# A graph attention kernel: gathered rows kept over 107 ring turns, source sums up to fourteen groups behind, and six of the last source copies on GpSimd

### What does this kernel compute?

```python
h = (xn @ W.T).reshape(n, H, D)                 # H = 8 heads, D = 32
h_src, h_dst = h[src], h[dst]
alpha = jnp.einsum('ehd,hd->eh', h_src, a_src) + jnp.einsum('ehd,hd->eh', h_dst, a_dst)
enc = jax.nn.relu(edge_attr @ edge_W.T + edge_b).reshape(-1, H, D)
alpha = alpha + jnp.sum(enc * h_dst, axis=-1)
alpha = jnp.where(alpha >= 0, alpha, 0.2 * alpha)
amax = jax.ops.segment_max(alpha, dst, num_segments=n)
ex = jnp.exp(alpha - amax[dst])
denom = jax.ops.segment_sum(ex, dst, num_segments=n)
out = jax.ops.segment_sum(h_src * (ex / jnp.maximum(denom[dst], 1e-10))[..., None], dst, num_segments=n)
```

### What does the change do?

`keep_turn` spreads the keeps with a factor of 107 in place of 104, so that the last one falls in turn 109 in place of 106. The buffers for sums that are not closed yet hold 14 groups in place of 11. Sets of groups 98 and later may stand up to four in a turn in place of two; of these twelve, GpSimd makes six (98, 100, ... 108), behind its last gather and the last keep, with a semaphore of its own. By the program's own lists the sets of groups 97 to 109 stood in turns 106 to 112 and now stand in turns 109 to 112.

```diff
--- before.py
+++ after.py
@@ -881,7 +881,7 @@
 
 def keep_turn(g):
 
-    return 2 + (g - EARLY) * 104 // (NG - 1 - EARLY) if g >= EARLY else 0
+    return 2 + (g - EARLY) * 107 // (NG - 1 - EARLY) if g >= EARLY else 0
 
 
 def spread_turns():
@@ -889,7 +889,7 @@
     turns = []
     for q in range(NQ):
         turn = max(q + 1, keep_turn(min(q, NG - 1)))
-        while turns.count(turn) >= 2:
+        while turns.count(turn) >= (2 if q < LATE else 4):
             turn += 1
         turns.append(turn)
     assert turns == sorted(turns) and max(t - q for q, t in enumerate(turns)) <= SPREAD - 2
@@ -927,7 +927,8 @@
     return values
 
 
-SPREAD = 11
+SPREAD = 14
+LATE = NG
 
 
 def mix_tile(fn):
@@ -960,6 +961,8 @@
         rows_in = gather_semaphores(c, R)
         rows_out = [sem(f"rows_out{s}") for s in range(R)]
         onehotT_ready, collected, spread = sem("onehotT_ready"), sem("collected"), sem("s_src_spread")
+        spread_late = sem("s_src_spread_late")
+        by_pool = lambda q: q >= LATE and (q - LATE) % 2 == 0
         enc_made, enc_ready, hdst_made, prod_ready = (
             sem("enc_made"), sem("enc_ready"), sem("hdst_made"), sem("eprod_ready"))
         ones_ready = sem("ones_ready")
@@ -1039,6 +1042,14 @@
                     pool.wait_ge(rows_out[n % R], 16 * (n // R))
                     pool.wait_ge(collected, n - R + 1)
                 gather_rows(nc, g, n % R, htab, src, msg, rows_in[n % R])
+            for q in range(LATE, NQ, 2):
+                tiles = load_tiles(nc, mybir.EngineType.Pool, tile_row, q)
+                pool.wait_ge(collected, NG - EARLY)
+                pool.wait_ge(sum_step, q - SPREAD + 1)
+                for k in range(QUAD):
+                    nc.gpsimd.tensor_copy(s_src[:, q % SPREAD, 2 * k:2 * k + 2, :].rearrange("p e h -> p (e h)"),
+                                          alpha[:, bass.ds((tiles[k] + AHEAD) * HEADS, 2 * HEADS)]
+                                          ).then_inc(spread_late, 1)
 
         @block.tensor
         def _(pe):
@@ -1144,7 +1155,7 @@
 
             def spread_s_src(T, s, i):
                 for q in range(NQ):
-                    if turns[q] == T:
+                    if turns[q] == T and not by_pool(q):
                         tiles = load_tiles(nc, mybir.EngineType.Activation, tile_row, q)
                         last = min(q, NG - 1)
                         if last >= EARLY:
@@ -1210,7 +1221,10 @@
                 for q in range(NQ):
                     if turns[q] + 2 == T:
                         dve.wait_ge(red_ready, QUAD * (q + 1))
-                        dve.wait_ge(spread, QUAD * (q + 1))
+                        late = sum(by_pool(n) for n in range(q + 1))
+                        dve.wait_ge(spread, QUAD * (q + 1 - late))
+                        if by_pool(q):
+                            dve.wait_ge(spread_late, QUAD * late)
                         r = red[:, q % SPREAD, :, :]
                         mine = alpha[:, q * TILES * HEADS:(q + 1) * TILES * HEADS].rearrange("p (k h) -> p k h", k=TILES)
                         V.tensor_tensor(r, r, s_src[:, q % SPREAD, :, :], ALU.add).then_inc(sum_step, 1)
```

### Where does the old version spend its time?

One profiled execution on the slowest core, in us unless ns is written; L12 is line 12 of the kernel. 1 busy time (PEld: TensorE's weight loads), 2 busy tenths in 40 slices (PEclk: granted clock), 3 DMA queues, 4 the chain that ended last, 5 costly groups with the idle time before them and its releaser, 6 DMA issues. The chain is left out here.

```text
span 2837.9 us, 49212 instructions
## 1 busy us (share of the span) xinstructions
PE 2318.4 (82%) x10496; PEld 1683.9 (59%) x10497; DVE 1873.2 (66%) x4161; ACT 1160.6 (41%) x2656; POOL 1167.4 (41%) x1091
## 2 busy tenths in 40 slices
PE   5699578876887888627999999442999999999997
PEld 3455355655655655416777777341677777777675
DVE  6555588887888987798999998652344433333343
ACT  5355266766667766624443344220111111111111
POOL 1377477777777777303211110484111111111111
PEclk9799789999999999858999999555999999999998
DMA  7789689999998998415999997683222222222221
GB/s 230 211 263 312 211 272 288 293 293 274 292 296 277 304 290 279 126 60 169 297 294 296 293 295 249 235 285 129 31 34 34 34 32 34 32 33 34 34 34 23
DMA packets 301088, 532.24 MB, mean 188 GB/s; under 512 B 47568, under 2 KB 182541, under 8 KB 288189
## 3 DMA queue, kind: packets, MB, share of 16 engines
q1 hardware_dynamic: 227100, 287.53, 33.0%
q0 software_dynamic: 58736, 135.68, 19.0%
q10 hardware_dynamic: 15152, 108.04, 10.0%
HBM read 346.82 MB, written 184.23 MB: 187 GB/s over the span
## 5 line engine op out<-in xcount | busy, mean ns | idle before, releaser
L585 POOL DMA_INDIRECT msg<-htab,big x784 | 749.5, 956 | 290.6 <-issue 235.7
L1071 PE MATMUL banks<-big,onehotT 128*128 x1760 | 510.0, 415 | 44.8 <-DVE eprod L1201 40.6
L1981 POOL DMA_INDIRECT out<-big,node x105 | 163.2, 1554 | 708.7 <-DVE big L2086 701.5
L1531 PE MATMUL banks<-msg,onehot 128*128 128x264 f32 x1760 | 422.5, 394 | 14.7 <-DVE msg L1486 6.4
L1071 PEld LDWEIGHTS banks<-big,onehotT 128*128 128x128 f32 x1760 | 318.1, 201 | 116.8 <-issue 76.8
L2034 PE MATMUL banks<-w,big 128*128 x1680 | 381.5, 380 | 2.4 <-DVE big L2077 2.4
L1201 DVE TENSOR_TENSOR eprod<-banks,enc 128x528 f32<-128x528 f32 x440 | 306.2, 705 | 115.7 <-PE banks L1071 74.1
L2012 PE MATMUL banks<-big 128*128 x840 | 380.3, 596 | 0.4 <-issue 0.2
L1531 PEld LDWEIGHTS banks<-msg,onehot 128*128 128x128 f32 x1760 | 327.2, 191 | 84.9 <-issue 30.4
L2034 PEld LDWEIGHTS banks<-w,big 128*128 128x128 f32 x1680 | 320.3, 191 | 90.9 <-issue 52.4
L1120 ACT ACTIVATE enc<-banks 128x512 f32<-128x512 f32 x440 | 259.1, 592 | 129.2 <-DVE eprod L1201 108.8
(11 more groups left out here) (326 smaller groups left out, 2918.5 us busy)
## 6 DMA issues: line engine op xcount, KB each, us to landing
msg<-mtab SPq DMA_DIRECT2D x440, 264.0 KB, 3.6
mtab<-msg ACTq DMA_DIRECT2D x98, 1056.0 KB, 5.6
dl_all<-dlrows SPq DMA_DIRECT2D x110, 256.0 KB, 6.3
big<-xs SPq DMA_DIRECT2D x105, 132.5 KB, 2.1
msg<-htab,big POOLq DMA_INDIRECT x784, 4.2
big<-in_w1t SPq DMA_DIRECT2D x8, 1024.0 KB, 10.5
w<-in_w2t SPq DMA_DIRECT2D x8, 1024.0 KB, 12.5
att_cols<-attr_parts SPq DMA_DIRECT2D x330, 24.0 KB
```

What stands on the lines that cost most here:

```text
L585: nc.gpsimd.indirect_dma_start(msg[:, slot, k, :], None, htab, bass.IndirectOffsetOnAxis(ap=src[:, t:t + 1], axis=0)).then_inc(gathered, 16)
L1071: last = nc.tensor.matmul(hdst_ps[b][:, e, :], onehotT[:, s % 2, 2 * k + e, :], hrows[:, bass.ds(blk[k], 1), :].rearrange("p o n -> p (o n)"),
L1531: last = nc.tensor.matmul(bank(mine[k]), onehot[:, s, 2 * k + e, :], msg[:, s, 2 * k + e, :], start=False, stop=(e == 1), skip_group_check ...
```

### What were the times without the change?

| | |
|---|---|
| median of three runs | 2838.08 us |
| profiled execution | 2839.95 us |
| its span | 2837.9 us |
| busy: TensorE matmul, VectorE, ScalarE, GpSimd | 2318.4, 1873.2, 1160.6, 1167.4 us |
| gathers, L585, 784 of them | busy 749.5 us, mean 956 ns, idle before them 290.6 us, of which issue 235.7 us |
| the stage's gathers begin; its last sum ends | 346.8 us; 1199.9 us |
| last gather issued | 1159.54 us |

### Faster or slower?

New time over old: 0.9977, so close to no change.

The changed kernel is a little faster: a median of 2832.88 us over 20 runs (2825.16 to 2843.87), against 2839.05 us over 20 runs of the kernel before (2833.01 to 2847.36). The ratio is 0.9977, with a 95% interval of 0.9969 to 0.9985: about 6.5 us. The profiled execution took 2825.16 us, the fastest of the 20, so lengths read from it are on the good side.

What follows compares the result with a forecast made beforehand. The prediction took the edge-scoring turns to run at their own pace, which ScalarE's work helps set. Its terms, 5 + 1 - 1 - 1, gave about 4 us less than 2838.1: 2834.0 us, range 2827 to 2840 us.

Steps and rivals of the forecast that it cites:

- the turns run at their own pace, which ScalarE's list of work helps to set: In the edge-scoring stage, GpSimd's gathers do not hold ScalarE, which waited once, 0.9 us, for rows; its work helps set turn length.
- the first half: In the edge-scoring stage, the turns run at their own pace, with ScalarE not held by GpSimd's gathers.
- The second half: In the edge-scoring stage, ScalarE's list of work helps to set the pace of the turns.
- The terms of the gain: Edge-scoring stage: about 5 us saved by the heavy turns going, and perhaps 1 us more from odd waits for rows.
- lighter turns 105 to 108: Late turns of the edge-scoring stage lose keeps or source-copy sets, saving about 3.4, 0.9 and 0.6 us: about 5 us.
- waits for rows: Odd waits for landed rows in the edge-scoring stage give perhaps 1 us more gain.
- the heavy turns: Late turns with a keep and two sets (8.8 us) or two sets (6.3 us), against 5.4 us without a keep; these go.
- The tail: End of the edge-scoring stage: not shorter; ScalarE still has seven sets, now behind the last keep, which adds about 1 us.
- the bound of 2 us: Stage's tail: a set on GpSimd takes at most about 2 us, six 12 us, up to 1.5 us past ScalarE.
- The way to the other side: Stage's tail: GpSimd sets cost 4 us, six 24 us; stage ends about 9 us later, 2847 us; slower by over 0.2%: 0.10.
- Room to spare: GpSimd's gather ring: later keeps make GpSimd wait for ring slots, but the ring has room to spare.

### Why was the prediction right, and where its steps missed?

Some words for what follows. A keep is ScalarE's store of a gathered group and its copy of the group's source sums; a set is four small copies of a group's source sums, with the tile numbers they need; a turn is one of the 110 passes over 8 tiles. "Activation n" is the distances activation, which ScalarE makes once for each turn. The factor (104 before, 107 after) spreads the 81 keeps over the turns.

**The direction and the size held, in part by luck.** A gain of about 4 us was forecast, to 2834.0 us; 2832.88 us was measured, 6.2 us under the median beside it. The ratio, 0.9977, lies just beyond the 0.2% line, on the side that had been given 0.36; within 0.2%, the likelier by the forecast, had 0.54, and the interval (0.9969 to 0.9985) holds both. The sum came out through terms that were each off and largely cancelled, so its closeness is luck.

**The main cause: less work stands behind the last gather.** The stage gathers its rows with 648 indirect DMAs of GpSimd, 1.25 us each (0.95 busy, 0.30 between). From the first to the last that took 812.7 us before and 814.2 us after, and 811 to 817 us in all seven kernels with every gather and no wait of over 6 us for a ring slot. Behind the issue of the last gather, up to the first operation of the next stage, came 43.8 us before and 26.8 us after. Two parts of the change shortened this, and each was run alone:

- The last sets. GpSimd, idle from its last gather on, makes six of them, and up to four stand in a turn. With this and the keeps of before, the ratio was 0.9987 (0.9978 to 0.9996), and from the last ReLU to the last sum it was 4.2 us in place of 10.5 us.
- The later keeps. The last group can be kept only when it has landed: in all eight kernels with every gather in place the last keep stood 6.5 to 10.5 us behind the issue of the last gather. Before, three of the 110 turns lay behind that keep, so the last ReLU ended 29.8 us after the last gather was issued; after, none does, and it ended 6.6 us after. With the later keeps but all sets on ScalarE, the ratio was 0.9993 (0.9981 to 1.0004), not clear of no gain, since 11.4 us came back behind the last turn. Moving the last keep the other way, from turn 106 to 102, cost 0.56% of the whole (ratio 1.0056), 16 us.

With both it was 0.9977. So the gain is made up of both parts, about 0.1% each; the intervals are too wide to rank them.

How far the landings themselves hold the turns was measured too, and it is the smaller part. With one gather in eight left out from group 50 on and the keeps of before, the rows lay ready well ahead, and yet the stage, from activation 0 to the next stage, got only 5.3 us shorter (848.2 to 842.9 us), where the changed kernel's profile has 15.3 us less. The later keeps also made the turns themselves shorter, and why is shown only in part (below).

**The step that failed: "the turns run at their own pace, which ScalarE's list of work helps to set".** Up to activation 98 the first half held: seven gathers in place of eight in each group from 50 on did not make the turns faster (747.2 against 745.2 us). The second half failed. Leaving out thirty of the 110 sets changed nothing (ratio 0.9996, and 746.2 us in place of 745.2 us): ScalarE waited 43.5 us more for VectorE and TensorE, about what the thirty sets had taken. ScalarE seldom waited for rows, but it did wait, 97.2 us for VectorE and 18.6 us for TensorE between 400 and 1150 us, ahead of its ReLUs alone. Behind activation 98 the first half failed as well: with the rows early, activations 98 to 109 took 72.6 us in place of 76.5 to 79.9 us. The reading of waits had ended at 1150 us, and a second wait for rows stands at 1155.80 us, in the last keep but one.

**The terms of the gain** were put far too low. 5 us were forecast from lighter turns 105 to 108 and 1 us from waits for rows. The profile has 825.1 us before and 804.4 us after between the activations 0 and 109, and 807.5 us with the later keeps alone: 18 to 21 us. Of these 11 to 13 us lie between 98 and 109. The landings account for 4 to 7 us of them (72.6 against 76.5 to 79.9 us, as above), so the term of 1 us was mis-sized. The three intervals ahead of activation 109, which the heavy turns fall in, took 20.5 us before and 18.3 us after: 2.2 us, where some 4 us had been put on them.

**The tail** was forecast not to get shorter, some 1 us longer by the keep. From the last ReLU to the last sum it was 10.5 us before and 12.5 us after; 2 us longer. A set on GpSimd took 1.61 us (1168.47 to 1170.08), within the bound of 2 us, against 1.47 us on ScalarE. The way to the other side, 4 us a set, did not happen.

**What was not foreseen at all took back about 8 us.** First, the next stage began 7.7 us after the last sum in place of 3.4 us. GpSimd's last copy was issued at 1175.62 us and its next operation came 9.5 us after that copy; in the kernel with GpSimd's copies and the keeps of before, where GpSimd had been done for 15 us when the last sum came, the exit was 3.5 us. So an engine that works up to the end of a stage makes its exit longer here; what fills the 9.5 us the profile doesn't say. Second, the stage that sums the messages took 480.0 us from its first to its last matmul, and 476.4 us before. All three kernels with GpSimd's copies have 480.0 to 480.3 us, the six others 476.0 to 477.1 us. Where these 3.5 us go was not found.

**GpSimd and the ring slots.** "Room to spare" held for the changed kernel, with one wait of 2.9 us, but barely: with the same keeps shifted by a fraction of a turn it waited 17.6 us once, at 706 us, and the kernel was slower than before (1.0028).

**What stays open.** Up to activation 98 the two kernels with 107 and no long halt took 735.5 and 740.6 us, those with 104 744.9 to 747.2 us. Freeing the gathers didn't bring these 4 to 12 us, and leaving out sets didn't. Two readings of the traces bear on it, and neither was tested by a run of its own. By the program's lists 72 keeps stand ahead of turn 98 with 107, and 74 with 104, and a turn with a keep was longer: between activations 5 and 99 it took 8.1 us on average, against 6.0 us without one, in the kernel before, 8.3 against 5.4 us in the changed one, and 8.2 against 6.0 us with the rows early. Two keeps fewer would be 4 to 6 us, as an estimate from these averages. The clock: TensorE's granted clock (full is 2.4 GHz, its lower level 1.2 GHz) was 0.966 and 0.961 of full speed in this stretch in these two, and 0.936 to 0.959 with 104. But among the kernels with 104 the lowest clock went with 747.2 us and the highest with 744.9 us, so it can be no more than a small part. Shifting the keeps against the mixing turns took the gain away and more, so it may also matter which turns have no keep: in the changed kernel 26 of 27 such turns are odd ones, before 12 of 24 up to the last keep. That is one run, with the halt of the gathers in it. Of the 11 to 13 us between activations 98 and 109, too, some 4 to 6 us (72.6 us with the rows early against 68.9 and 66.9 us with 107) do not come from the landings; 2 of them stand in the last three intervals, and the rest has no cause shown. The clock there was 0.975 and 1.000 with 107, 0.913 to 0.934 in the four kernels with 104 and every gather, and 0.953 with the rows early, and its part was not separated. Also, the stage is 15.3 us shorter in the changed kernel's profile while the medians differ by 6.2 us; 3.6 us of that are the sum stage, and the rest is within the 7.7 us by which this profile, the fastest of its 20 runs, lies under their median.

The Trainium skill, DMA: Bandwidth & Descriptors, section "SWDGE vs HWDGE vs iDMA", says that for a DMA issued from GpSimd a core of it computes the descriptors in software. The traces are in keeping with this: GpSimd is busy 0.95 us for each gather of 128 rows, and the stream kept its length (811 to 817 us) when the turns got faster or slower, as long as no ring slot was waited for longer than 6 us.

### What carries over to other kernels?

Look for the one stream in a pipelined stage that no other engine can speed up, and note when it ends; then count what stands behind its last consumer. Work that needs none of it belongs ahead of that point, and the engine that has issued the stream is free behind it. Free the stream in a run to see how much it really holds: here it was 5 us of 15. An engine that rarely waits for one of its inputs is not thereby the one that sets the pace: leave some of its work out and see, before it is made lighter. And when a schedule is shifted by a fraction of a turn, look again at the ring's waits near every place where the consumer does something long.

### What did the runs show that was not expected?

Leaving out thirty sets of ScalarE (1.47 us each where they stand alone) in a stage where ScalarE is busy for two thirds of the time moved nothing: 0.9996. ScalarE waited 43.5 us more for VectorE and TensorE in place of them.

A single wait of 17.6 us for a ring slot, 450 us ahead of the end of a stream, was paid in full: the last gather was issued at 1176.08 us in place of 1158.51 us.

Between the last operation of GpSimd in one stage and its first in the next lie 9.5 us in the two kernels in which it worked nearly to the end (9.50 and 9.49 us), where the exit of the others took 3.4 to 3.5 us from VectorE's last sum.
